# Self-attention with a pair's two heads in rows 0-48 and 64-112 of the stacked keys and queries

## The chip, the cores and the metric

The kernel runs on the 8 NeuronCores of one Trainium2 chip. Every core gets one of 2 batches and computes 256 of its 1024 rows of output; there is no exchange between cores, so each computes keys and values for all 1024 rows of its batch. The metric is the device time in microseconds of the slowest core. The engines of a core: TensorE (PE, with its weight loads PEld), VectorE (DVE), ScalarE (ACT), GpSimd (POOL), and SyncE (SP), which issues most transfers.

## The reference, cut to what matters

Two blocks in a row: a cross-attention to 64 context rows with modulated layer norms (layer 0), and a block of modulated layer norm, self-attention over 1024 rows, a second cross-attention to the same context, layer norm and a feed-forward of 1024 (layer 1). D is 256, there are 16 heads of 16, all in float32. The part that the change touches is the self-attention:

```
def mha(q_in, k_in, v_in, qw, qb, kw, kb, vw, vb, ow, ob):
    Q = (q_in @ qw + qb).reshape(Bq, Lq, H, DH)
    K = (k_in @ kw + kb).reshape(Bq, Lk, H, DH)
    V = (v_in @ vw + vb).reshape(Bq, Lk, H, DH)
    scores = jnp.einsum('bqhd,bkhd->bhqk', Q, K) / np.sqrt(DH)
    attn = jax.nn.softmax(scores, axis=-1)
    out = jnp.einsum('bhqk,bkhd->bqhd', attn, V).reshape(Bq, Lq, D)
    return out @ ow + ob
...
xn = ada_ln(x, t_emb, ln1_g, ln1_b, aff1_w, aff1_b)
x = x + mha(xn, xn, xn, ...)        # self-attention, L = 1024
x = x + mha(x, u, u, ...)           # cross-attention, 64 rows
```

## The kernel before, in words

**Engines and order.** The program is written by hand: each engine has its own list of instructions (`block.sync`, `block.gpsimd`, `block.tensor`, `block.vector`, `block.scalar`) and waits on semaphores. An engine's list runs strictly in the order in which it is written, SyncE's transfers too: a transfer whose wait is not yet satisfied holds all that are written behind it.

**Precision.** Queries and keys are split into a high part in the fast float32r format and a low part (the rest). A score is the sum of three products, high x high, low x high, high x low. They are had by one matrix product over stacked rows: `MOVED = (0, 1, 0)` says which part of the keys stands in each third of the stack `ka`, `MET = (0, 0, 1)` which part of the queries in that of `qm`. A pair of heads has 2 x 16 = `PAIR` = 32 rows in each third, so a stack is 96 rows (`MAX_ROW`). Row 96 holds ones in `ka` and the negated maximum of each query row in `qm`.

**Self-attention.** The 16 heads go in `NG` = 4 groups of `HG` = 4: two pairs, which `s` counts. ka holds 8 slots (group, s) of 1024 tokens. SyncE fills it by transfers from `qkT` in the core's own memory (`stack`, L291-L300): for each half of the tokens (`c`) and each group three transfers of 32 rows. The queries go from `q_masked` into qm (`queries`, L314-L320), three transfers for each group. q_masked is a copy of the queries `qoT` with the heads of one parity set to zero; ScalarE makes the high part (L1399-L1402) and VectorE the low part (L1159-L1162), each in two instructions. Thanks to the zeros a product over the pair's 96 rows gives the scores of one head alone.

A *unit* (`sa_scores`, L713) is one product of 128 queries of one head by 512 keys. 8 units make up the half of a group, 64 are all. Their results go in turn to three banks (`J_BANKS`); VectorE takes the negated maximum of each row (`sa_maximum`, L1168), which frees the bank. When a group's 16 units are done, VectorE joins the two halves (L1177), TensorE turns the maxima (L727), VectorE copies them (L1184), and SyncE writes them into row 96 of qm (L337, 8 pieces of 512 bytes). TensorE waits for that transfer (L830) before the group's first weights.

A *step* (L831-L856; 8 to a group, one for each block of 128 keys, 32 in all) is: two products of weights (`sa_weights`, L730), 97 rows, 128 keys by 512 columns, which are the two heads of a pair times 256 queries; the next two or three units of scores; and in every second step the attend blocks of two earlier steps (`sa_attend`, L738): for each of four heads a product of 128 x 32 values by 256 columns, whose outputs stand in four strips of 32 rows of one bank. In the profile each float32 product shows as two instructions, so two attend blocks are 16. ScalarE takes the exponential of each bank of weights (L1436), four banks in turn. The first 20 units (`EARLY`) are done ahead of step 0, interleaved with the projections of keys and values; unit 8 is the first that needs the keys of tokens 512-1023. Scores are used up in step 21.

**SyncE's list around it.** After the last transfer of layer 0: queries of group 0 (waits for the masks), keys of tokens 0-511 for groups 0 and 1, queries of group 1, the weight `w_soT`, keys of tokens 512-1023 for groups 0 and 1, queries of groups 2 and 3, keys of tokens 0-511 for group 2, the maxima of group 0, keys of tokens 512-1023 for group 2, keys of tokens 0-511 for group 3, the maxima of group 1, and so on (L322-L339).

**Fillers.** `keep_clock` (L589) is a product whose result nobody reads; it fills gaps of TensorE at a few places. Layer 0 uses ka too, with its own stack of 96 rows (`weights`, L529), and the feed-forward splits its hidden values into `h_parts` (L151), which lie in qm.

## Time and profile before

| what | value |
|---|---|
| median of 3 runs | 186.16 us (184.55 to 203.97) |
| the profiled execution, its own time | 184.93 us |
| its span (slowest core, core 3) | 183.1 us |
| spans of the 8 cores | 179.6 to 183.1 us |
| PE busy | 170.4 us, 93% |
| DVE busy | 111.2 us, 61% |
| ACT busy | 85.1 us, 46% |
| POOL busy | 41.3 us, 23% |
| scores L720, 64 products | 24.6 us of PE |
| weights L734, 64 products | 21.4 us of PE |
| attend L744, 256 instructions | 17.1 us of PE |
| maxima L1171, 64 | 40.4 us of DVE |
| exponentials L1436, 64 | 33.3 us of ACT |
| key transfers L299, 48 | 2.7 us from issue to landing |

All times are microseconds of one execution, counted from the first instruction of the core. Busy times of TensorE overlap (a product is counted until its modelled end), so the distance between starts tells more than a duration. An engine named SPq is SyncE's sequencer at work issuing a transfer; that is not counted as busy. "Idle before" names who released the engine.

### The profile page before, as it was taken

What the parts mean: (1) busy time and instruction counts of PE and PEld (TensorE: products, weight loads), DVE (VectorE), ACT (ScalarE), POOL (GpSimd) and SP (SyncE); (2) the same over time, 40 slices, a digit from 0 to 9 for tenths busy, and PEclk for the clock granted to TensorE, in tenths of its full rate; (3) what the DMA queues carried; (4) which work ended last, traced back from release to release, by engine and by line L of the source; (5) the groups of instructions that cost most, each with busy time, mean ns of one, the idle gap of its engine ahead of it and who ended that gap; (6) DMA issues with size and microseconds to landing.
All of it is one profiled execution on the core that took longest, in us unless ns stands there. A gap on an engine that the chain in (4) does not pass through costs nothing.

```text
span 183.1 us, 3098 instructions; the slowest of 8 cores (179.6 to 183.1 us)
## 1 busy us (share of the span) xinstructions
PE 170.4 (93%) x1187; PEld 116.3 (64%) x1187; DVE 111.2 (61%) x256; ACT 85.1 (46%) x177; POOL 41.3 (23%) x53
## 2 busy tenths in 40 slices
PE   6688979999899999999989999999989999999994
PEld 2244566667687686657866555656456567778993
DVE  2744996354343846847889897797840027293680
ACT  4004594703443335514225565757759732701820
POOL 1320669400000202006498001000330072005000
PEclk9999999999999999999999999999999999999999
DMA  6899876699000000598945715400000000000001
GB/s 100 264 266 348 288 185 161 164 290 235 17 0 4 0 2 0 120 213 188 218 96 140 231 37 150 165 6 0 0 4 0 2 5 0 0 0 4 0 0 57
DMA packets 7455, 18.12 MB, mean 99 GB/s; under 512 B 1456, under 2 KB 2064, under 8 KB 6928
## 3 DMA queue, kind: packets, MB, share of 16 engines
q1 hardware_dynamic: 7072, 15.76, 33.1%
q0 software_dynamic: 288, 2.10, 3.5%
q8 instruction: 9, 0.15, 0.3%
q10 hardware_dynamic: 80, 0.07, 0.1%
q14 instruction: 6, 0.05, 0.1%
HBM read 9.75 MB, written 0.26 MB: 55 GB/s over the span
## 4 chain that ended last, share of the span: by engine, by line
PE 76%; DVE 11%; DMA 6%; ACT 2%; issue 2%; SPq 1%; DVEq 0%; ACTq 0%
PE ps L744 8%; PE ps L734 8%; PE ps L720 7%; PE ps L507 7%; PE ps L519 6%; DMA w_ada<-in_w_ada 4%; PE ps L962 4%; PE ps L575 4%; DVE negmax_half L1171 4%; PE ps L972 3%; PE ps L565 2%; PE ps L548 2%; PE ps L584 2%; PE ps L768 2%; PE ps L501 2%
## 5 line engine op out<-in xcount | busy, mean ns | idle before, releaser
L1171 DVE TENSOR_REDUCE negmax_half<-ps 128x1 f32<-128x512 f32 x64 | 40.4, 683 | 9.4 <-PE ps L720 9.2
L1436 ACT ACTIVATE probs<-ps 128x512 f32<-128x512 f32 x64 | 33.3, 603 | 15.7 <-PE ps L734 15.4
L720 PE MATMUL ps<-ka,qm 96*128 96x512 f32 x64 | 24.6, 448 | 0.9 <-DMA ka<-qkT 0.4
L734 PE MATMUL ps<-qm,ka 97*128 97x512 f32 x64 | 21.4, 420 | 0.0
L744 PE MATMUL ps<-probs,w_ada 128*32 128x256 f32 x256 | 17.1, 385 | 0.0
L353 POOL TENSOR_TENSOR rstd<-spread,minus_half 128x4 f32<-128x4 f32 (+1 forms) x6 | 5.2, 867 | 52.7 <-DVE spread L1015 39.1
L720 PEld LDWEIGHTS ps<-ka,qm 96*128 96x128 f32 x64 | 12.0, 188 | 7.8 <-DVE negmax_half L1171 3.8
L1319 ACT ACTIVATE probs<-ps 128x512 f32<-128x512 f32 x16 | 8.5, 598 | 13.2 <-PE ps L540 13.2
L734 PEld LDWEIGHTS ps<-qm,ka 97*128 97x128 f32 x64 | 10.7, 189 | 4.8 <-issue 2.8
L1033 DVE TENSOR_REDUCE negmax<-ps 128x16 f32<-128x1024 f32 x8 | 9.7, 1222 | 6.4 <-PE ps L519 6.1
L519 PE MATMUL ps<-kbd,qkT 128*128 128x512 f32 x48 | 12.1, 397 | 1.4 <-DVE qkT L1025 1.4
L519 PEld LDWEIGHTS ps<-kbd,qkT 128*128 128x128 f32 x48 | 8.7, 188 | 4.4 <-issue 2.7
L1309 ACT ACTIVATE qkT<-ps,small 128x512 fp32r<-128x512 f32 x8 | 5.5, 685 | 12.7 <-PE ps L507 12.7
L744 PEld LDWEIGHTS ps<-probs,w_ada 128*32 128x32 f32 x256 | 6.7, 109 | 7.3 <-ACT probs L1436 3.2
L599 PE MATMUL ps<-xT 128*128 128x512 f32 x8 | 7.8, 1101 | 1.4 <-DVE xT L1091 1.4
L367 POOL TENSOR_TENSOR x_tok<-x_tok,bc 128x512 f32<-128x512 f32 (+1 forms) x5 | 8.5, 1707 | 2.0 <-PE ps L762 1.4
L1303 ACT ACTIVATE xT<-ps,ada_b,ada_a 128x512 f32<-128x512 f32 x8 | 5.8, 771 | 5.5 <-PE ps L501 5.5
L1190 DVE RECIPROCAL rec_g<-ps 128x8 f32<-128x8 f32 x4 | 0.8, 207 | 12.3 <-PE ps L753 12.3
L584 PE MATMUL ps<-w_sa,xT 128*128 128x256 f32 x32 | 8.2, 382 | 0.0
L428 POOL TENSOR_TENSOR w_ada<-w_ada,bc 128x256 f32<-128x256 f32 x8 | 5.7, 729 | 10.7 <-ACT w_ada L1330 10.7
L962 PE MATMUL ps<-w_kv,xT 128*128 128x128 f32 x64 | 7.6, 277 | 0.0
L575 PE MATMUL ps<-w_p,outT 128*128 128x256 f32 x32 | 7.6, 385 | 0.0
(173 smaller groups left out, 305.6 us busy)
## 6 DMA issues: line engine op xcount, KB each, us to landing
ka<-qkT SPq DMA_DIRECT2D x48, 128.0 KB, 2.7
w_ada<-in_w_ada SPq DMA_DIRECT2D x4, 512.0 KB, 8.3
qm<-probs SPq DMA_DIRECT2D x12, 128.0 KB, 2.5
x_tok<-in_x SPq DMA_DIRECT2D x2, 512.0 KB, 8.6
w_sa<-in_w_sa SPq DMA_DIRECT2D x1, 1024.0 KB, 16.6
w_ca<-in_w_ca SPq DMA_DIRECT2D x1, 1024.0 KB, 10.7
xT<-in_w POOLq DMA_DIRECT2D x1, 1024.0 KB, 7.3
xh<-in_w POOLq DMA_DIRECT2D x1, 1024.0 KB, 7.1
```

What stands on the lines that cost most here:

```text
L367: nc.gpsimd.tensor_tensor(rows, rows, bc[:, BROAD.index(name)].unsqueeze(1).to_broadcast([P, n, D]), ALU.add).then_inc(done, 1)
L507: last = nc.tensor.matmul(bank(c, 2 + o), w[:, d, o * P:(o + 1) * P], xT[:, d, c * CH:(c + 1) * CH], start=(d == 0), stop=(d == DB - 1))
L519: last = nc.tensor.matmul(bank(c, i % 2 * 2 + d), qkT[:, l, d, at:at + P], kbd[:, 0, r, d, :], start=(k == 0), stop=(k == len(PRODUCTS) - 1))
L575: last = nc.tensor.matmul(bank(c, 2 + i // 2)[:, i % 2 * D:(i % 2 + 1) * D], outT[:, d, at:at + P], w_p0[:, d, :], start=(d == 0), stop=(d ...
L584: last = nc.tensor.matmul(ps[:, SA_VALUE_BANKS[c][i // 2], i % 2 * D:(i % 2 + 1) * D], xT[:, d, at:at + P], w_sa[:, 2, d, :], start=(d == ...
L720: nc.tensor.matmul(job_bank(("scores", u)), qm[0:MAX_ROW, g, hp, s, i * P:(i + 1) * P], ka[0:MAX_ROW, 2 * g + s, h * CH:(h + 1) * CH], sta ...
L734: nc.tensor.matmul(ps[:, T_BANKS[u % len(T_BANKS)], :].rearrange("p (e n) -> p e n", e=2), ka[0:MAX_ROW + 1, 2 * g + s, kb * P:(kb + 1) * ...
L744: last = nc.tensor.matmul(ps[32 * j:32 * j + 32, PV_BANK, 0:OWN], v_grp[:, kb, g * HG + j, :], sa_probs[:, step % 4, j, :], start=(kb == 0 ...
L962: last = nc.tensor.matmul(ps[:, 2 * i + f // 4, f % 4 * P:(f % 4 + 1) * P], w_1[:, d, f * P:(f + 1) * P], x2T[:, d, i * P:(i + 1) * P], st ...
L1033: nc.vector.tensor_reduce(negmax[:, c, i, :], ps[:, k:k + 2, :].rearrange("p d (h k) -> p (d h) k", k=LK), AX.X, ALU.max, negate=True).the ...
L1171: nc.vector.tensor_reduce(negmax_half[:, h, g, n:n + 1], job_bank(("scores", u)), AX.X, ALU.max, negate=True).then_inc(sa_job_taken, 1)
L1436: nc.scalar.activation(to, ps[:, T_BANKS[u % len(T_BANKS)], :], ACT.Exp, scale=SCALE).then_inc(sa_exp_done, 1)
```

## The change

Every head gets rows of its own. The two heads `e` of a pair stand in rows 64e to 64e+47, as three parts of 16 rows, and row 64e+48 holds the ones and the maxima. A product over these 48 rows gives one head's scores without any zeros, so q_masked and its four instructions go, and qm is half as large.

- `key_stack` replaces `stack` for the self-attention: six transfers of 16 rows in place of three of 32 for each half of the tokens and each group. Layer 0 keeps `stack` with 32 rows.
- `queries` reads qoT itself: six transfers of 16 rows in place of three of 32 for each group. It waits for the high and low queries, not for the masks.
- The maxima of a group go in two transfers, four rows of maxT_g into each of rows 48 and 112; all waits for them count 32 for 16. The ones take two transfers, the second (`fill_ones(0)`) behind the queries of group 1, as layer 0 uses row 48.
- The units of a half group are reordered so that the two heads of a pair follow one another (`e = n % 2`).
- `sa_weights` becomes four products for each step, 49 rows by 256 columns, for s and e in turn. The two heads go to two banks and the two pairs to the halves of a bank; the heads' places in `probs` follow.
- h_parts moves from qm to slots 4-7 of ka. `keep_clock` reads 128 rows of pick and maxT in place of 96 rows of pick and ka.

```
-MAX_ROW = len(MOVED) * PAIR
+STACK = len(MOVED) * PAIR
+HALF = P // 2
+MAX_ROW = len(MOVED) * DH
...
-        qm = sb("qm", [NG, 2, DB, OWN], F32R)
+        qm = sb("qm", [NG, DB, OWN], F32R)
...
+            def fill_ones(e):
+                at = e * HALF + MAX_ROW
+                sp.dma_start(ka[at:at + 1].bitcast(F32).rearrange("r a (q n) -> r (a q) n", n=NP * L // P),
+                             ones[:]).then_inc(ones_in, 16)
+
+            def key_stack(c, groups):
+
+                for g in groups:
+                    for part, ready in enumerate((k_high, k_low)):
+                        sp.wait_ge(ready[c], DB)
+                        for r, l in enumerate(MOVED):
+                            if l == part:
+                                tokens = slice(c * CH, (c + 1) * CH)
+                                for e in range(2):
+                                    to, at = e * HALF + r * DH, g * PAIR + e * DH
+                                    sp.dma_start(ka[to:to + DH, g * DB:(g + 1) * DB, tokens].bitcast(F32),
+                                                 qkT[at:at + DH, l, :, tokens].bitcast(F32)).then_inc(ka_in[c][g], 16)
...
             def queries(g):
-                for part in range(2):
-                    sp.wait_ge(q_masks[part], 2)
+                for part, ready in enumerate((sq_high, sq_low)):
+                    sp.wait_ge(ready, DB)
                     for r, l in enumerate(MET):
                         if l == part:
-                            sp.dma_start(qm[r * PAIR:(r + 1) * PAIR, g].bitcast(F32),
-                                         q_masked[g * PAIR:(g + 1) * PAIR, part]).then_inc(qm_in[g], 16)
+                            for e in range(2):
+                                to, at = e * HALF + r * DH, g * PAIR + e * DH
+                                sp.dma_start(qm[to:to + DH, g].bitcast(F32),
+                                             qoT[at:at + DH, l].bitcast(F32)).then_inc(qm_in[g], 16)
 
             queries(0)
-            stack(0, range(2), k_high, k_low)
+            key_stack(0, range(2))
             queries(1)
+            fill_ones(0)
...
                 sp.wait_ge(sa_job_taken, JOB["maxima", g] + 1)
-                to = qm[MAX_ROW:MAX_ROW + 1, g].bitcast(F32).rearrange("r e s (q n) -> r (e s q) n", n=P)
-                sp.dma_start(to, maxT_g[0:UNITS, g % 2, :].bitcast(F32)).then_inc(sa_max_in[g % 2], 16)
+                for e in range(2):
+                    at = e * HALF + MAX_ROW
+                    to = qm[at:at + 1, g].bitcast(F32).rearrange("r s (q n) -> r (s q) n", n=P)
+                    sp.dma_start(to, maxT_g[e * UNITS // 2:(e + 1) * UNITS // 2, g % 2, :].bitcast(F32)).then_inc(
+                        sa_max_in[g % 2], 16)
...
             def sa_scores(u):
                 g, h, n = UNIT[u]
-                hp, s, i = n // (2 * OB), n // OB % 2, n % OB
+                s, i, e = n // (2 * OB), n // 2 % OB, n % 2
+                at = e * HALF
...
-                nc.tensor.matmul(job_bank(("scores", u)), qm[0:MAX_ROW, g, hp, s, i * P:(i + 1) * P],
-                                 ka[0:MAX_ROW, 2 * g + s, h * CH:(h + 1) * CH], start=True,
+                nc.tensor.matmul(job_bank(("scores", u)), qm[at:at + MAX_ROW, g, s, i * P:(i + 1) * P],
+                                 ka[at:at + MAX_ROW, 2 * g + s, h * CH:(h + 1) * CH], start=True,
                                  stop=True).then_inc(sa_job_full, 1)
...
-            def sa_weights(g, kb, s):
-                u = (g * TB + kb) * 2 + s
-                if u >= len(T_BANKS):
-                    pe.wait_ge(sa_exp_done, u - len(T_BANKS) + 1)
-                nc.tensor.matmul(ps[:, T_BANKS[u % len(T_BANKS)], :].rearrange("p (e n) -> p e n", e=2),
-                                 ka[0:MAX_ROW + 1, 2 * g + s, kb * P:(kb + 1) * P], qm[0:MAX_ROW + 1, g, :, s, :], start=True,
-                                 stop=True).then_inc(sa_st_full, 1)
+            def sa_weights(g, kb):
+
+                for s in range(2):
+                    for e in range(2):
+                        u = (g * TB + kb) * 2 + e
+                        rows = slice(e * HALF, e * HALF + MAX_ROW + 1)
+                        if s == 0 and u >= len(T_BANKS):
+                            pe.wait_ge(sa_exp_done, u - len(T_BANKS) + 1)
+                        done = nc.tensor.matmul(ps[:, T_BANKS[u % len(T_BANKS)], s * OWN:(s + 1) * OWN],
+                                                ka[rows, 2 * g + s, kb * P:(kb + 1) * P], qm[rows, g, s, :], start=True,
+                                                stop=True)
+                        if s == 1:
+                            done.then_inc(sa_st_full, 1)
...
-            dve.wait_ge(sq_low, DB)
-            for hp in range(2):
-                nc.vector.tensor_scalar(q_masked[:, 1, hp], qoT[:, 1].bitcast(F32), even_mask[:, hp:hp + 1], None,
-                                        ALU.mult).then_inc(q_masks[1], 1)
...
-            act.wait_ge(sq_high, DB)
-            for hp in range(2):
-                nc.scalar.activation(q_masked[:, 0, hp], qoT[:, 0].bitcast(F32), ACT.Copy,
-                                     scale=even_mask[:, hp:hp + 1]).then_inc(q_masks[0], 1)
```

## Rows read from the trace of the kernel before

**Rows 1.** The page's chain of waits, shares of the span by engine.

```profile
PE 76%; DVE 11%; DMA 6%; ACT 2%; issue 2%; SPq 1%; DVEq 0%; ACTq 0%
```

**Rows 2.** Windows, groups 0, 1, 3: length, PE, PEld, DVE, ACT, POOL, clock, DMA, GB/s.

```profile
97.57:110.68 13.11, 12.98 (x85) 7.23 (x84) 11.87 (x22) 8.37 (x16) 2.66 (x4) 1.00 0.53 150
110.68:123.60 12.92, 12.92 (x104) 7.58 (x100) 10.47 (x19) 8.65 (x17) 0.20 (x1) 1.00 0.33 106
...
136.10:147.50 11.40, 11.40 (x115) 6.52 (x114) 1.12 (x6) 8.81 (x18) 0.00 (x0) 1.00 0.00 1
```

**Rows 3.** Timeline, two steps: start, length in us, engine, line, what, count.

```profile
108.53 0.63 PE L734 MATMUL ps<-qm,ka 97*128 97x512 f32 x2
109.00 0.75 PE L720 MATMUL ps<-ka,qm 96*128 96x512 f32 x2
109.68 1.07 PE L744 MATMUL ps<-probs,w_ada 128*32 128x256 f32 x16
...
112.86 1.07 PE L744 MATMUL ps<-probs,w_ada 128*32 128x256 f32 x16
...
108.10 2.06 ACT L1436 ACTIVATE probs<-ps 128x512 f32<-128x512 f32 x4 [1.54 <-PE ps L734]
...
108.50 2.48 DVE L1171 TENSOR_REDUCE negmax_half<-ps 128x1 f32<-128x512 f32 x4 [0.31 <-PE ps L720]
```

**Rows 4.** Timeline of SyncE's queue, from the queries to the maxima of group 0.

```profile
72.86 2.95 SPq L319 DMA_DIRECT2D qm<-probs  x3
75.85 3.81 SPq L299 DMA_DIRECT2D ka<-qkT  x6
79.70 1.82 SPq L319 DMA_DIRECT2D qm<-probs  x3
...
83.02 3.81 SPq L299 DMA_DIRECT2D ka<-qkT  x6
...
90.59 1.92 SPq L299 DMA_DIRECT2D ka<-qkT  x3
95.56 0.78 SPq L337 DMA_DIRECT2D qm<-maxT_g  x1
```

**Rows 5.** Issue times by line: ns min/median/max, first and last start.

```profile
L299 SPq DMA_DIRECT2D ka<-qkT x48: 585/588/1724, 21.5 to 110.3; - x48
...
L337 SPq DMA_DIRECT2D qm<-maxT_g x4: 685/695/777, 95.6 to 133.9; - x4
...
L344 SPq DMA_DIRECT2D out<-x_tok x2: 332/337/342, 178.4 to 181.0; - x2
```

**Rows 6.** Chain of waits, 78 to 98 us: start, length, what.

```profile
84.35 2.89 DMA ka<-qkT
```

**Rows 7.** Timeline of the high and low queries.

```profile
70.62 0.84 ACT L1397 ACTIVATE qoT<-ps,small 128x256 fp32r<-128x256 f32 x2 [4.04 <-PE ps L695]
...
73.48 0.87 DVE L1156 SCALAR_TENSOR_TENSOR qoT<-ps,small,qoT 128x256 fp32r<-128x256 f32 x2
```

**Rows 8.** Timeline at the first weights and at the start of group 3.

```profile
97.57 0.70 PE L734 MATMUL ps<-qm,ka 97*128 97x512 f32 x2
...
133.94 0.69 SPq L337 DMA_DIRECT2D qm<-maxT_g  x1
...
136.10 1.15 PE L734 MATMUL ps<-qm,ka 97*128 97x512 f32 x4
```

**Rows 9.** Core 7: window (columns as rows 2), timeline of L474; then the same, core 3.

```profile
13.00:15.00 2.00, 2.00 (x20) 1.67 (x22) 0.00 (x0) 1.22 (x2) 0.00 (x0) 0.50 1.07 304
...
14.45 0.95 PE L474 MATMUL ps<-w_ada,stems 128*32 128x128 f32 x16
...
14.38 0.66 PE L474 MATMUL ps<-w_ada,stems 128*32 128x128 f32 x16
```

**Rows 10.** Chain of waits: full-width products of 256 columns in float32.

```profile
65.16 3.70 PE ps L575 x16
```

More of the change, by code:

```diff
@@ L157, in build @@
         spreading = xh[:, QB:TB, :]
-        q_masked = probs[:, 0:NP // 2].rearrange("p a n -> p (a n)").rearrange("p (l e s n) -> p l e s n", l=2, e=2, s=DB)
         sa_probs = probs[:].rearrange("p a n -> p (a n)").rearrange("p (r j n) -> p r j n", r=4, j=HG)
@@ L591, in keep_clock @@
                 for _ in range(n):
-                    nc.tensor.matmul(ps[:, k, :], pick[0:MAX_ROW, 0, :], ka[0:MAX_ROW, 0, 0:CH], start=True, stop=True)
+                    nc.tensor.matmul(ps[:, k, :], pick[:, 0, :], maxT[:, 0, :], start=True, stop=True)
             pe.wait_ge(blank_made, 1)
@@ L825, in _ @@
             pe.wait_ge(vtx_step, 2)
-            pe.wait_ge(ones_in, 16)
+            pe.wait_ge(ones_in, 32)
             for c in range(NC):
@@ L829, in _ @@
             for g in range(NG):
-                pe.wait_ge(sa_max_in[g % 2], 16 * (g // 2 + 1))
+                pe.wait_ge(sa_max_in[g % 2], 32 * (g // 2 + 1))
                 for kb in range(TB):
                     step = g * TB + kb
-                    for s in range(2):
-                        sa_weights(g, kb, s)
+                    sa_weights(g, kb)
                     for u in step_units(step):
@@ L1170, in sa_maximum @@
                 dve.wait_ge(sa_job_full, JOB["scores", u] + 1)
-                nc.vector.tensor_reduce(negmax_half[:, h, g, n:n + 1], job_bank(("scores", u)),
+                at = n % 2 * UNITS // 2 + n // 2
+                nc.vector.tensor_reduce(negmax_half[:, h, g, at:at + 1], job_bank(("scores", u)),
                                         AX.X, ALU.max, negate=True).then_inc(sa_job_taken, 1)
```

31 lines of the change are left out of this document (15 added, 16 removed).

## The prediction, made before the changed kernel was run

> **What bounds the kernel now.** I read the chain of waits first. It is 76% TensorE [rows 1], so this kernel ends when TensorE's list of work ends; the question for each edit is what TensorE does at that place. The stage that the change rewrites is self-attention, and the busy times by group of four heads [rows 2] show it: 49.9 us from the first product of weights at 97.57 [rows 8] to 147.5, TensorE busy in nearly all of it. VectorE is close behind while there are scores to reduce (11.87 of 13.11 us in the first group, 10.47 of 12.92 in the second), and ScalarE is next in the last group (8.81 of 11.40).
>
> Inside a group the timeline repeats every two steps. One attend block starts at 109.68, the next at 112.86 [rows 3]: 3.18 us, in which TensorE runs four products of weights, four of scores (two every 0.47 us, 0.234 each, from the starts 108.53 and 109.00) and 16 instructions of attend (1.0 us), with about 0.2 us lost where the attend block begins and ends. Four maxima of VectorE in a row take 2.48 us, four exponentials of ScalarE 2.06 [rows 3]. So a faster TensorE could win at most 3.18 - 2.48 = 0.7 us per two steps while scores last, and less where VectorE has its other work.
>
> The second thing to read is SyncE's queue, which looks idle by its busy share and is not. Between the end of the query projection and the first weights it issues one transfer after another: three for each group's queries, three for each (half of the tokens, group) of keys [rows 4]. Six key transfers take 3.81 us of issue, 0.64 each; three query transfers 1.82, 0.61 each. The first weights wait for the transfer of the maxima issued at 95.56; before it the queue had 3.05 us of slack (90.59 + 1.92 = 92.51 against 95.56).
>
> **The change, part by part.**
>
> *Products in two row groups.* Scores: same count, 48 rows for 96; neighbours in order are now the two heads of a pair, one in rows 0-47, the other in 64-111, into different banks. Weights: 128 products of 256 columns for 64 of 512. The trace has no product on rows 64 and up. The nearest row is the attend block, whose four heads write four column strips: 16 instructions of 256 columns in 1.00 us, 63 ns each, where full-width float32 instructions of 256 columns take 3.70 / 16 = 231 ns [rows 3, 10]. So parts of the array do run side by side. If two row halves do too, two steps of weights cost 8 x 0.12 / 2 = 0.5 us (0.12 is half of the 0.234 of 512 columns) in place of 0.94 and scores about the same, in place of 0.94; TensorE then needs some 2.2 us for what took 3.18. If they do not, it is 8 x 0.12 = 0.96 for 0.94, no gain. Ends: nothing, or 1 us per two steps; I take the overlap, since the attend rows show it for the other axis. The Trainium skill ("TensorE: Matmul & The Clock Gate", Part 3) says that matmuls on distinct row groups run concurrently; the row bears out only its column half.
>
> What the loop gains is then set by VectorE, ScalarE and the transfer at a group's start. First group: 13.11 against 11.87 busy, at most 1.2. Second: at most 2.4. Third: the scores run out midway, and join, turn, copy and transfer then follow one another, so only its first half gains, half of the second's: about 1. Last: 11.40 us, of which ScalarE needs 8.8 and TensorE about 9.5, so 1.8. Together 6.4. Against that, the maxima of a group now go in two transfers, issued one behind the other: the rows show 0.69 us for one and 2.16 from issue at 133.94 to the product at 136.10 [rows 5, 8]. That adds 0.75 to a path that had no slack there, and little at the other boundaries, and that does not shorten when the two steps beside it do (0.3 each). Three boundaries at 0.9 us: 2.7. Net gain of the loop: **3.7 us** (from -1 to 6).
>
> *The masks.* Two ScalarE and two VectorE instructions go. ScalarE's end of the high queries is 70.62 + 0.84 = 71.46 [rows 7], and SyncE can start there, not at 72.86. The low queries end at 73.48 + 0.87 = 74.35; the masks of 0.9 us behind them leave VectorE's path to the low keys. Keys high still wait for the projection, which ends at about 74. The keys' transfers are behind the queries on the queue, so the 0.9 is worth nothing by itself.
>
> *SyncE's queue.* This carries the forecast. Each key transfer of 32 rows becomes two of 16 rows, each query transfer likewise, and there is one more row of ones. Does a transfer of half the rows issue in half the time? The rows say no: the transfer of the maxima, 8 pieces of 512 bytes, takes 685 to 777 ns to issue, a key transfer of 64 pieces 588, and the store of 128 rows 337 [rows 5]. The duration does not follow the size. Ends: 0.33 us (the store) and 0.78 (the longest maxima); I take 0.64 and 0.61 each, those of the same kind. The queue then reads:
> - queries of group 0, high: 71.46 + 4 x 0.61 = 73.9; wait for the low part, 74.35; two more: 75.6 (before: 75.85).
> - keys, tokens 0-511, groups 0 and 1: 12 x 0.64: 83.3. Group 0's last is issued at 78.8, the third of the six from 75.85 at 77.1 now: +1.7 us for the first score, and for all of TensorE behind it.
> - queries of group 1: 86.9; ones and w_soT: 88.2.
> - keys, tokens 512-1023, groups 0 and 1: 95.8. Group 0's are issued at 92.0 and land at 94; before, they were issued at 84.35 and landed 2.89 later, at 87.24, where the chain of waits already runs through them [rows 6]. TensorE stands still before unit 8 until 94: 6.7 us later than now.
> - queries of groups 2 and 3, 12 x 0.61: 103.2; keys of group 2, tokens 0-511: 107.0 (before 92.5).
> - maxima of group 0: 107.0 and 107.8, landing 2.0 after the second (95.56 to 97.57 before [rows 4, 8]): **109.8, 12.2 us later.**
> TensorE's own path to these maxima is 94 + (95.56 - 87.24) = 102.3, plus the switches below, so the queue is the later by about 4 us. 28 more issues x 0.62 = 17.5 us, less the slack of 3.05, the start 1.4 earlier and the wait of 0.9 before 83.02, is the same 12.2. Nothing covers this time: only 20 score units may run ahead of the weights, and their maxima end before. The keys of group 3 and the second half of group 2 are issued by 115.8, ahead of their use (steps 9 and up, after 120).
>
> *Clock.* TensorE has two idle stretches, 6 us before unit 8 and some 5 us before the weights. The granted clock was 0.50 on core 7 from 13 to 15 us, early on, where TensorE waits for the first inputs, and the same 16 instructions took 0.95 us there against 0.66 on core 3 at full clock [rows 9]. The filler products, which hold the clock now, are not enough for gaps of this length. The first part of the loop then runs at 1.2 GHz: two steps of 1.3 us take 2 x 2.2, so up to 2 us; I take **1.5** (0 to 2.5).
>
> *Free.* The keep-clock product reads 128 rows for 96 with the same columns: same time. The move of h_parts to ka's last slots, the order of the maxima's columns and of the heads in probs change no instruction. Mixed with full products, each early score in a row half may cost a switch as the attend blocks do (0.1 us each side, 12 units, 2.4 us), under the cover of the queue's 4 us; without that cover it would all show.
>
> Sum, against the profiled execution's own 184.93 (span 183.1): 184.9 + 12.2 + 1.5 - 3.7 = 194.9, say **195 us**. The median of the runs, 186.16, lies 1.2 above that execution.
>
> **The rivals.**
> - *No overlap of the row halves.* Same queue, no gain in the loop, the 0.75 at each boundary only partly hidden (1.0): 184.9 + 12.2 + 1.5 + 1 = 199.6. For it: no row shows two row halves at work. Against: the attend rows.
> - *Cheap issues (the other side: faster).* One mechanism: SyncE's issue of a 16-row transfer costs half, 0.32 us. Then the queue reaches the maxima no later than now, and the start stays at 97.6: 184.9 - 3.7 = 181.2. It decides below 0.45 us, where the queue passes the maxima at about 97. For it: the store's 337 ns. Against: the 8-piece transfer's 695. The Trainium skill ("DMA: Bandwidth & Descriptors", Issuing engines are not separate DMA queues) calls the sequencer's time to start a DMA "usually small relative to the DMA itself"; taken here, it would make the doubling free.
> - *In between*, 0.45 us an issue: keys of the second half land at 89.4, +2.2: 184.9 + 2.2 - 3.7 = 183.4, no change to be told.
> - *Worse than forecast.* Switches and a low clock together delay TensorE's own path from 94 beyond the queue (94 + 8.3 + 2.4 + up to 8 at half clock = 112), and the loop starts at 114: 203.
>
> **How the numbers follow.** Forecast 0.58, no overlap 0.17, worse 0.08: 0.83 slower. Cheap issues 0.09, in between 0.08. The range 189 to 202 holds the first two with their bounds (low: issues of 0.60, loop gain 5.5, no clock loss, 190; high: no overlap with 2.5 for the clock, 201) and leaves out the two light cases and most of the worst. About 2% is what a measurement of this kernel can tell from no change: faster 0.09, same 0.08, slower 0.83.
>
> **What would show it.** Key transfers on SyncE at 0.55 to 0.65 us each (the forecast) or near 0.3; the maxima of group 0 issued near 107; TensorE idle before the first score of tokens 512-1023 and before the first weights, at a clock of 0.5 in or behind the gap; products of weights of a pair starting within some 20 ns of one another, and two steps of 2.5 to 2.7 us bounded by VectorE. The forecast is wrong if the issue of half a transfer is cheap, or if the waits for the maxima do not move.

## The result, and the profile after

The changed kernel takes 215.31 us in the median of four runs (212.77 to 217.64), against 193.89 (184.55 to 203.97) for the kernel before in the same session. Every ratio, here and below, counts undisturbed executions alone, which leaves out two of the four of before (201.63 and 203.97): 213.6 against 185.4 us, a ratio of 1.152 [1.123, 1.181]. The medians of before in the later sessions were 184.8 to 185.9. The sign of the forecast was right, its size was not: 195 us, with a range to 202, meant about 9 us more; the kernel lost some 28.

The profiled execution took 214.44 us. The first thing to read is the spread of the cores (core, span, mean granted clock of TensorE), which was 179.6 to 183.1 us before:

```profile
core 0: 197.8 us, clock 0.931
core 1: 212.7 us, clock 0.831
```

The others lie between 200.6 and 210.3, at clocks of 0.862 to 0.898. Eight copies of one program on like data differ by 15 us, and their order is nearly that of their clocks. The page of the changed kernel (core 1) shows where: the granted clock in 40 equal slices of the span, in tenths (of before it is 9 in every slice):

```profile
PEclk9999999999999999955555555555556999999999
```

A 5 is half clock, 1.2 GHz: from about 91 us to 163. The windows of core 1 (length; busy time and count of PE, PEld, DVE, ACT, POOL; granted clock; DMA share; GB/s) show what TensorE did at the time:

```profile
85.00:90.00 5.00, 1.40 (x6) 0.70 (x4) 1.05 (x2) 0.60 (x1) 2.21 (x4) 1.00 0.55 128
90.00:95.00 5.00, 3.82 (x8) 2.12 (x9) 0.96 (x2) 0.00 (x0) 0.00 (x0) 0.61 0.51 94
...
115.00:120.00 5.00, 5.00 (x25) 2.65 (x26) 5.00 (x9) 3.59 (x7) 0.00 (x0) 0.50 0.84 228
...
155.00:160.00 5.00, 5.00 (x36) 2.75 (x34) 2.48 (x4) 2.45 (x5) 0.00 (x0) 0.50 0.02 3
165.00:170.00 5.00, 4.93 (x68) 2.62 (x59) 0.58 (x4) 4.29 (x10) 0.65 (x1) 1.00 0.00 0
```

In 85 to 90 TensorE is busy for 1.40 of 5 us, and the clock falls behind it. That was forecast. What was not is the next 70 us: TensorE is busy for 4.98 to 5.00 of every 5 us from 95 on, and the clock stays at 0.50 until 163, some 3 us after the last scores. Core 6 did the same. On the other six cores the clock came back while scores were still being made, 9 us (core 0) to 28 us (core 5) after the first weights. At half clock the loop is bound by TensorE alone; VectorE and ScalarE are each busy for half of the time.

One idle stretch is not among the forecast's two, the one before the first score. On core 0 (start, length, what, count, and in brackets the wait before):

```profile
83.02 0.70 PE L745 MATMUL ps<-ka,qm 48*128 48x512 f32 x3 [3.26 <-issue]
```

It is 2.0 to 3.3 us on the eight cores, 0.4 to 0.8 in the kernel before, and behind it the clock fell for some 3 us on six of them, at 80 to 84 us. The stretch before the keys of tokens 512-1023 is 3.2 to 4.8 us, where 6 were forecast.

The long gap on core 1 has the cause that the forecast named. SyncE's queue on core 1 (start, length, transfers), to be read beside [rows 4]:

```profile
68.86 4.01 SPq L339 DMA_DIRECT2D qm<-qoT  x6
72.92 7.70 SPq L319 DMA_DIRECT2D ka<-qkT  x12
...
85.61 8.17 SPq L319 DMA_DIRECT2D ka<-qkT  x12
93.82 7.36 SPq L339 DMA_DIRECT2D qm<-qoT  x12
101.22 3.80 SPq L319 DMA_DIRECT2D ka<-qkT  x6
107.37 1.41 SPq L360 DMA_DIRECT2D qm<-maxT_g  x2
```

Twelve half-size key transfers take 7.70 us, 0.64 each, as six of full size took 3.81. The chain of waits runs through the queue's issues, one behind the other, from 71.75 to 88.84, and then:

```profile
88.84 2.29 DMA ka<-qkT
91.18 0.79 PE ps L745
```

So the first product on the second half of the tokens starts at 91.18. On core 1 of the kernel before it started at 84.55: 6.6 us later, where 6.7 were forecast ([rows 6] are of core 3, and the cores of one execution differ by up to 3 us there). The queue is through with its list at 105.02 on core 1, and at 109.66 on core 0 (its queries begin at 72.01 there). The maxima go at 107.37 on core 1: 2.35 us after the queue is free, so on this core they wait for TensorE's own list, which runs at half clock. On core 0 they go at 109.71, right behind the queue.

In milestones (us; first transfer of the maxima, first weights, last attend instruction, span; the loop is the time from the first weights to the last attend instruction):

| core, kernel | maxima | weights | last attend | loop | span |
|---|---|---|---|---|---|
| 1, before | 92.8 | 94.8 | 144.4 | 49.6 | 180.6 |
| 1, after | 107.4 | 113.4 | 176.7 | 63.3 | 212.7 |
| 0, before | 92.7 | 94.7 | 144.3 | 49.6 | 180.4 |
| 0, after | 109.7 | 112.3 | 161.9 | 49.6 | 197.8 |

Core 1 divides cleanly. The queue, from the old issue of the maxima to its own new end: 105.0 - 92.8 = **12.2 us**. The maxima behind TensorE's slow list: 107.4 - 105.0 = 2.4. From the maxima to the weights: 6.0 for 2.0, 4.0, TensorE's list again. The loop: **+13.7**. The rest: -0.2. Sum 32.1 = 212.7 - 180.6.

### The profile page after: what moved, and what is told of

Read it like the earlier page. It is cut to its first block, busy times and chain, and to the rows that moved or that the text cites. A ratio compares the mean times of both kernels' runs of the same rounds, so it can differ in the third digit from the quotient of the medians.

```text
span 212.7 us, 3263 instructions; the slowest of 8 cores (197.8 to 212.7 us)
## 1 busy us (share of the span) xinstructions
PE 195.5 (92%) x1251; PEld 123.7 (58%) x1251; DVE 110.0 (52%) x254; ACT 84.1 (40%) x175; POOL 41.4 (19%) x53
## 4 chain that ended last, share of the span: by engine, by line
PE 74%; DVE 9%; SPq 8%; DMA 3%; ACT 2%; issue 2%; POOL 1%; DVEq 0%; ACTq 0%; POOLq 0%
PE ps L745 11%; PE ps L775 11%; PE ps L763 8%; PE ps L543 5%; SPq L319 5%; PE ps L992 3%; PE ps L599 3%; PE ps L1002 3%; PE ps L531 2%; DMA x_tok<-in_x 2%; PE ps L616 2%; PE ps L838 2%; SPq L339 2%; PE ps L589 2%; PE ps L608 2%
## 5 line engine op out<-in xcount | busy, mean ns | idle before, releaser
L745 PE MATMUL ps<-ka,qm 48*128 48x512 f32 x64 | 31.9, 677 | 6.8 <-DMA ka<-qkT 4.8
L775 PE MATMUL ps<-probs,w_ada 128*32 128x256 f32 x256 | 25.7, 540 | 0.0
L745 PEld LDWEIGHTS ps<-ka,qm 48*128 48x128 f32 x64 | 14.1, 291 | 18.3 <-DVE negmax_half L1198 7.2
L763 PEld LDWEIGHTS ps<-qm,ka 49*128 49x128 f32 x128 | 16.6, 276 | 9.6 <-issue 6.6
L763 PE MATMUL ps<-qm,ka 49*128 49x256 f32 x128 | 21.9, 413 | 0.1
L775 PEld LDWEIGHTS ps<-probs,w_ada 128*32 128x32 f32 x256 | 8.4, 139 | 10.6 <-ACT probs L1459 5.7
L608 PE MATMUL ps<-w_sa,xT 128*128 128x256 f32 x32 | 10.5, 462 | 0.0
L608 PEld LDWEIGHTS ps<-w_sa,xT 128*128 128x128 f32 x32 | 6.7, 223 | 3.2 <-issue 2.5
L479 POOL CAST qkT<-xh 128x2048 fp32r<-128x2048 f32 x1 | 1.9, 1889 | 30.8 <-PE ps L745 30.8
```

The costliest lines, as they stand in the source:

```text
L608: last = nc.tensor.matmul(ps[:, SA_VALUE_BANKS[c][i // 2], i % 2 * D:(i % 2 + 1) * D], xT[:, d, at:at + P], w_sa[:, 2, d, :], start=(d == ...
L745: nc.tensor.matmul(job_bank(("scores", u)), qm[at:at + MAX_ROW, g, s, i * P:(i + 1) * P], ka[at:at + MAX_ROW, 2 * g + s, h * CH:(h + 1) * ...
L763: done = nc.tensor.matmul(ps[:, T_BANKS[u % len(T_BANKS)], s * OWN:(s + 1) * OWN], ka[rows, 2 * g + s, kb * P:(kb + 1) * P], qm[rows, g, s ...
L775: last = nc.tensor.matmul(ps[32 * j:32 * j + 32, PV_BANK, 0:OWN], v_grp[:, kb, g * HG + j, :], sa_probs[:, step % 4, j % 2 * 2 + j // 2, : ...
```

## The experiments

Three theories stood after this. **A**: the gaps of the queue drop the clock, and products in row halves do not bring it back. **B**: queue and gaps are the whole cause; what form the products have plays no part. **C**: products in row halves lose the clock by themselves, gap or none.

**The queue alone.** The kernel before, its products untouched, each key and query transfer as two, the maxima as two, and the ones where the changed kernel has them.

```
-  sp.dma_start(ka[r*PAIR:(r+1)*PAIR, ...], qkT[g*PAIR:(g+1)*PAIR, ...])
+  for e in range(2):
+      to, at = r*PAIR + e*DH, g*PAIR + e*DH
+      sp.dma_start(ka[to:to+DH, ...], qkT[at:at+DH, ...])
```

> The kernel before, with each 32-row transfer of self-attention's keys and queries cut into two of 16 rows, the maxima of a group into two of four rows, and the ones sent twice: SyncE's list is as long as in the changed kernel, while the products keep their 96 and 97 rows and the masks stay. Theory A (the gaps let the clock fall, and the products on row halves do not bring it back while the loop lasts): the first weights start at 110 to 113 us as in the changed kernel, but the full-height products bring the clock back within about 5 us; spans 194 to 198, time 196 to 200 us. Theory B (the long queue with its gaps is the whole cause, the form of the products plays no part in the clock): the clock stays at half for 30 us and more on some cores as in the changed kernel; 208 us or more. Theory C (the products on row halves lose the clock by themselves, gap or not): as theory A here.

Measured: 202.85 us, ratio 1.097 [1.090, 1.104]: above the 196 to 200 of A and C, below the 208 of B. The weights start at 109.8 to 112.7 (in the changed kernel at 111.1 to 117.4). The windows of core 0 (columns as above), where TensorE waits for the maxima and then starts on the loop:

```profile
110.00:115.00 5.00, 2.34 (x6) 1.89 (x7) 0.69 (x2) 1.08 (x2) 1.54 (x2) 0.72 0.46 81
115.00:120.00 5.00, 5.00 (x21) 3.64 (x23) 3.84 (x8) 3.25 (x6) 0.00 (x0) 0.59 0.92 265
120.00:125.00 5.00, 4.97 (x44) 2.71 (x37) 4.49 (x10) 2.17 (x4) 0.00 (x0) 1.00 0.26 53
```

The clock falls in the gap and is back at full between 113.5 and 119.1 on every core, 4 to 6 us after the first weights, with full-height products behind it; in the changed kernel that took 9 to 49 us. The loop takes 51.0 to 51.7 us. So the transfers cost some 17 to 18 us, the clock's own losses around the gaps included, and B falls: much the same gaps with other products give the clock back soon. From the maxima to the weights it takes 2.55 us on core 0 for 1.98 before, and there the second transfer is what is waited for:

```profile
110.89 1.64 DMA qm<-maxT_g
112.66 1.19 PE ps L754 x2
```

**The products alone.** The changed kernel with as many key and query transfers as before, three for three; the maxima still go in two. It leaves out the right placing of the rows: heads are mixed and 16 rows hold old data, so every product has its size, but its output is not that of the attention. This holds for all kernels below that build on it.

```
-  for e in range(2):
-      to, at = e*HALF + r*DH, g*PAIR + e*DH
-      sp.dma_start(ka[to:to+DH, ...], qkT[at:at+DH, ...])
+  for to, n, l in ((0, PAIR, 0), (HALF, PAIR, 0), (PAIR, DH, 1)):
+      sp.dma_start(ka[to:to+n, ...], qkT[g*PAIR:g*PAIR+n, l, ...])
```

> The changed kernel's products (48 and 49 rows in two row halves, pairs of heads in turn) with the number of key and query transfers of before: three for a group and half of the tokens, of 32, 32 and 16 rows. The rows are not put where they belong (heads mixed, 16 rows filled once with layer 0's queries), so the scores are of wrong rows; every product, maximum and exponential has its full size. The maxima still go in two transfers. Theories A and B: no long gaps, weights start at 97 to 99 us, clock 1.0 throughout, two steps take 2.95 us at full clock, time 181 to 184 us, that is 1 to 3 us faster than before. Theory C: the clock falls to half inside the loop though it is entered warm; 195 us or more.

Measured: 194.96 us (190.73 to 200.2; before 184.81), ratio 1.040 [1.030, 1.051], where A and B had expected 181 to 184. The first weights start at 97.1 on core 6 and there is no gap ahead of them, but:

```profile
98.00:100.00 2.00, 1.64 (x11) 0.84 (x11) 2.00 (x4) 2.00 (x5) 0.19 (x1) 1.00 1.07 177
100.00:102.00 2.00, 1.90 (x8) 0.98 (x8) 2.00 (x4) 1.77 (x4) 0.00 (x0) 0.82 0.85 344
102.00:104.00 2.00, 2.00 (x17) 0.59 (x16) 1.38 (x3) 0.00 (x0) 0.00 (x0) 0.50 0.50 197
```

TensorE comes into the loop at full clock, is busy for 5.5 of these 6 us, and is at half clock from 101.3 on, 4 us after the first weights. Six cores of eight lost it so, 3.4 to 5.5 us after their first weights. Cores 4 and 7 kept the clock:

```profile
core 4: 181.8 us, clock 0.991
...
core 6: 188.9 us, clock 0.937
core 7: 181.8 us, clock 0.991
```

Core 4's loop takes 47.5 us, 2.1 less than before. C holds: the products lose the clock without the queue, though not on every core.

**Fillers in the gaps.** The changed kernel with full-height filler products where TensorE waits.

```
+  keep_clock(10, ...)          # before the first scores
+  if u == UNITS: keep_clock(26, ...)   # before the second half of the tokens
+  keep_clock(10, ...)          # before the first weights
```

> The changed kernel with filler products on full height in its gaps: 10 before the first score, 26 before the first score of tokens 512-1023, 10 before the first weights (0.23 us each). Theory A: the clock holds at 1.0 up to and through the loop on nearly all cores, the queue's delay stays (maxima of group 0 issued at 107 to 110 us), time 192 to 197 us. Theory B: the same if the clock is held, since the queue is the cause of the gap. Theory C: the clock falls in the loop nevertheless, 205 us or more.

Measured: 210.37 us in the median of five runs (207.79 to 213.79), against 184.81 for the kernel before, where A and B had expected 192 to 197. On core 0 the fillers do their work, and the loop undoes it:

```profile
90.00:95.00 5.00, 5.00 (x23) 4.13 (x23) 0.69 (x1) 0.34 (x1) 1.43 (x2) 1.00 0.65 140
...
115.00:120.00 5.00, 5.00 (x31) 2.61 (x32) 3.52 (x6) 2.03 (x4) 0.00 (x0) 0.50 0.96 272
```

The clock is 1.00 through the gap at 90 and 0.50 at the start of the loop, on all cores, for 10 to 31 us. C again.

**Two queues.** The changed kernel; up to the first weights, the transfers of each pair's second head go out from ScalarE.

```
-  for e in range(2): sp.dma_start(qm[...], qoT[...])
+  sp.dma_start(...)    # e = 0
+  act.dma_start(...)   # e = 1, between ScalarE's own steps
```

> The changed kernel with the transfers of the pairs' second heads (rows 64-111) up to the first weights issued by ScalarE, so that SyncE's list up to the maxima has as many issues as before (one more for the ones). Theories A and B: weights start at 98 to 102 us, clock 1.0, the loop 2 to 4 us shorter than before; time 182 to 187 us, all of the loss gone. If the issues of one queue were not the cause of the late start (for instance if the transfers' landing were), the start stays at 107 us or later and the time above 192. Theory C: 200 us or more.

Measured: 195.73 us in the median of four runs (192.55 to 200.7) against 184.81, between the 182 to 187 of A and B and the 200 of C. The first maxima go at 94.6 to 97.2 and the weights start at 98 to 100.5, where they started at 111 to 117: one queue's issue time was the delay of the start, since the same transfers, from two issuers, give it back. Seven cores still lost the clock in the loop; the spans are 183.5 to 190.8.

**One head's products in a row.** The kernel of the products alone; scores and weights of one head one after the other, so that neighbours lie in the same row half.

```
-  s, i, e = n // (2*OB), n // 2 % OB, n % 2
+  e, s, i = n // (2*OB), n // OB % 2, n % OB
```

> The kernel of e2 (products of 48 and 49 rows, before's number of key and query transfers, scores of wrong rows) with the four units and the two weights of one head in a row, as the kernel before orders them, so that neighbours lie in the same row half and (but for one in four) can't overlap. In e2 six of eight cores fell to half clock within 8 us of the first weights though they entered them warm. Theory C1 (what counts is how much of the array's height a product uses): the clock falls here too, on most cores, in the same place; spans 185 to 190. Theory C2 (what counts is that overlapping products leave the engine idle between pieces): TensorE is as continuously busy as in the kernel before, the clock stays at 1.0 on all cores, spans 182 to 185, two steps take 3.2 us.

Measured: 193.81 against 185.94, ratio 1.046 [1.035, 1.056]; five cores of eight lost the clock. Runs of the two halves still met and overlapped for the most part: on core 4, which kept the clock, the loop takes 47.8 us, 47.5 in the kernel of the products alone. So this run told nothing apart.

**Fillers in the loop.** The kernel of the products alone with two full-height products of 256 columns ahead of the weights, in the first six steps.

```
+  if g*TB + kb < 6:
+      for e in range(2):
+          nc.tensor.matmul(ps[:, bank, 0:OWN], pick[:, 0, :], maxT[:, 0, 0:OWN], ...)
```

> The kernel of e2 with two full-height filler products of 256 columns ahead of the weights of each of the steps 0 to 5 (0.12 us each, into banks that the weights then overwrite). If the fall of the clock at the loop's start is what e2 lost, all cores stay at 1.0, the loop takes 47.5 to 49 us on all of them as on cores 4 and 7 of e2, spans 181 to 184, time 183 to 186. If something else made e2's unprofiled runs (190 to 200 us) slow, the time stays at 190 or more.

Measured: 186.24 against 185.94, ratio 1.006 [1.002, 1.010]. The windows of core 0, at the place where core 6 fell above:

```profile
96.00:100.00 4.00, 4.00 (x22) 2.57 (x22) 2.94 (x5) 1.71 (x4) 2.51 (x3) 1.00 0.78 148
100.00:105.00 5.00, 4.90 (x42) 2.83 (x41) 4.10 (x8) 2.93 (x6) 0.00 (x0) 1.00 0.57 226
```

The loop runs at full clock on all cores and takes 48.3 us. With 12 added products this kernel is 6 us faster by the ratios (9 by the medians) than without them, and within 1% of the kernel before. The loop gains 1.3 of 49.6. The start loses 2.6 us on core 0, 1.5 of them ahead of the maxima and 1.1 between the maxima and the first product of the loop (3.1 for 2.0). Nothing waits for a transfer there; the chain runs through TensorE's own list, scores and fillers in turn, to the loop:

```profile
96.84 0.66 PE ps L618 x2
97.50 0.24 PE ps L766 x2
```

**Both fillers in the changed kernel**, gaps and loop:

```
+  keep_clock(10), keep_clock(26), keep_clock(10)   # as above
+  two 256-column products a step, steps 0 to 5     # as above
```

> The changed kernel with fillers in its gaps (as e3) and in the steps 0 to 5 (as f2): the clock should hold throughout, so that only the longer queue and the overlap of products are left. Weights start at 110 to 113 (15 to 18 us later than before), loop 47.5 to 49 (before 49.6), spans 194 to 198, time 195 to 199 us: the forecast of 195 was then right but for its term for the clock. If the clock is not the rest of the loss, the time stays above 205.

Measured: 203.67 against 185.94, ratio 1.095 [1.085, 1.106]. The cores of its profile:

```profile
core 0: 201.3 us, clock 0.949
...
core 3: 194.3 us, clock 1.000
```

This is above the 195 to 199 that was expected if the clock held, and below the 205 if it was not the cause. Cores 2, 3, 4, 5 and 7 are the forecast's case without its term for the clock, the queue in full and no loss of clock: their spans are 194.1 to 197.7 us. The forecast without that term is 193.4 us, a span of 191.6, so that up to 6 us of its miss are not the clock's. On core 7, the slowest of the five, they are 3.4 in the start (113.2 for 109.8) and 2.5 in the loop (48.4 for 45.9, which is 49.6 less the gain of 3.7). Cores 0, 1 and 6 lost the clock for 14 us, from 112 to 115 on, all the same, so that the two fillers a step were not enough here.

**Two queues and the loop's fillers.** The two edits together, in the changed kernel.

```
   act.dma_start(...)                            # second heads, as in the two queues
+  two 256-column products a step, steps 0 to 5
```

> The kernel of e4 (second heads' transfers from ScalarE's queue) with the fillers of f2 in the steps 0 to 5. Weights start at 98 to 100 (before 94 to 97.6), loop 47.5 to 49, clock 1.0: time 184 to 188 us, level with the kernel before or up to 2% slower; it would be faster only if the start came below 97.

Measured: 187.12 against 185.94, ratio 1.009 [1.005, 1.012], clock 1.00 throughout. With both causes taken away, 1.6 of the 28 us are left, though 12 products more are done.

What about the products loses the clock? Two readings were left: **C1**, that 48 rows of 128 drive too little of the array, and **C2**, that the pairs finish early and TensorE idles more.

**One half only.** The kernel of the products alone, with all of them in rows 0 to 48, none side by side.

```
-  rows = slice(e*HALF, e*HALF + MAX_ROW + 1)
+  rows = slice(0, MAX_ROW + 1)
```

> The kernel of e2 with every product of scores and weights reading rows 0-47 or 0-48 (the scores of the second heads are those of the first, so they are wrong): same count, height and columns as e2, but all in one row half, so that no two can overlap. f1 left most of the overlap in place and did not tell the two causes apart; this one has none. Theory C1 (a product of 48 rows counts for little, whatever its neighbours): TensorE is continuously busy as in the kernel before, and the clock falls at the start of the loop on most cores all the same; spans 186 to 195. Theory C2 (it is the time left idle by the overlap): the clock stays at 1.0 on all cores, two steps take 3.2 us, spans 183 to 186.

Measured: 226.71 against 185.07, ratio 1.227 [1.224, 1.230]. The windows of core 3:

```profile
100.00:102.00 2.00, 2.00 (x14) 1.69 (x14) 1.52 (x3) 1.79 (x4) 0.56 (x1) 1.00 1.01 173
102.00:104.00 2.00, 2.00 (x10) 1.41 (x8) 2.00 (x4) 1.86 (x5) 0.00 (x0) 0.77 0.74 311
110.00:120.00 10.00, 10.00 (x53) 5.74 (x53) 4.68 (x9) 3.47 (x7) 0.53 (x1) 0.50 0.32 100
```

TensorE has no idle time, and the clock falls at 103 and stays at 0.50 through the loop, on all eight cores, which lie within 221.3 to 223.6. In two of the three other executions one core of eight kept the clock; its span was 188.6 and 189.1 us, the others' 221.1 to 225.3. So idle time is not needed for the loss (against C2 alone). That it is the height (C1) is the likely reading and is not fully shown: this kernel also has twice as many products of weights, of half the columns, and no run took the height alone.

**Half the columns.** The kernel before, full height, with 256 columns of scores and weights where it has 512.

```
-  ka[0:MAX_ROW, 2*g + s, h*CH:(h + 1)*CH]
+  ka[0:MAX_ROW, 2*g + s, h*CH:h*CH + OWN]
```

> The kernel before (96 and 97 rows, all its transfers) with scores and weights of 256 columns for 512 (half of the scores and weights are left out; the maxima and exponentials keep their full size): full-height products that leave TensorE about as much idle time as the overlap does. Theory C1: the clock stays at 1.0, loop some 47 us, spans 177 to 181. Theory C2: the clock falls within 8 us of the first weights on most cores, spans 183 or more.

It leaves out half of the scores and weights. Measured: 183.25 us in the median of four runs (179.57 to 183.86), 185.07 for the kernel before. Windows of core 1:

```profile
96.00:98.00 2.00, 1.54 (x10) 0.97 (x8) 2.00 (x5) 0.97 (x2) 2.00 (x4) 1.00 0.59 138
98.00:100.00 2.00, 1.79 (x8) 1.21 (x8) 2.00 (x4) 2.00 (x6) 1.87 (x2) 1.00 0.89 210
...
102.00:104.00 2.00, 2.00 (x19) 0.95 (x12) 0.72 (x2) 0.00 (x0) 0.00 (x0) 0.50 0.90 377
```

With full height and a part of the work gone, the clock fell too on seven cores, for 7 to 17 us; core 0 kept it, and its span is 173.4 us. So less busy time loses the clock as well (C2), and neither reading holds alone.

**The second transfer of the maxima from ScalarE**, on the two queues with fillers:

```
-  for e in range(2): sp.dma_start(qm[e*HALF + MAX_ROW ...], maxT_g[...])
+  sp.dma_start(...)                  # e = 0
+  act.dma_start(...)                 # e = 1, behind key_stack(0, 2)
```

> The kernel of f4 with the second transfer of each group's maxima issued by ScalarE beside SyncE's, not behind it. In f2 and f4 the first weights come 3.1 us after the first maxima transfer is issued, before 2.0. If the second transfer behind the first is what costs that, the first weights come 2.3 us after it and the boundaries of groups shrink by up to 0.7 us each: time 184.5 to 186 us, level with the kernel before. If it is not, the time stays at 187.

Measured: 196.27 against 185.07, ratio 1.054 [1.052, 1.057]. Timeline and windows of core 0:

```profile
96.93 0.73 SPq L360 DMA_DIRECT2D qm<-maxT_g  x1
98.64 1.16 ACTq L1482 DMA_DIRECT2D qm<-maxT_g  x1
101.28 0.47 PE L762 MATMUL ps<-maxT,pick 128*128 128x256 f32 x2 [1.03 <-DMA qm<-maxT_g]
```

```profile
100.00:102.00 2.00, 0.97 (x8) 0.62 (x8) 0.31 (x1) 0.00 (x0) 0.72 (x2) 1.00 0.67 120
102.00:104.00 2.00, 2.00 (x14) 1.31 (x10) 1.29 (x2) 1.09 (x3) 0.57 (x1) 0.55 0.23 42
```

The transfer stands behind three key transfers on ScalarE's queue and goes 1.7 us after SyncE's. TensorE waits 1.03 us for it, in the bracket of the third row, and every core loses the clock, between 100.1 and 104.5. One us of wait goes with 9 us of time. The run was made to take away the 1.1 us between the maxima and the weights, which were put down to the second transfer; as the chain above shows, they are TensorE's own list.

**The same, with the maxima ahead of the keys on ScalarE, and three fillers before the weights:**

```
+  send_maxima(0)
   key_stack(0, 2)
-  send_maxima(0)
+  keep_clock(3, ...)          # TensorE, before the loop
```

> The kernel of g3 with ScalarE's transfer of the first maxima moved ahead of its three transfers of group 2's keys, and three more fillers ahead of the weights. In g3 that transfer was issued 1.7 us after SyncE's, TensorE stood idle for 1.0 us before the first weights, and the clock fell on all cores, though the loop has its fillers. If it was the short wait that tipped the clock, it holds here, the first weights come 2.3 us after the first maxima transfer (f4: 3.1), and the time is 184.5 to 186.5 us, level with the kernel before. If the clock falls as in g3, the cause is in ScalarE's transfers inside the loop, and the time stays above 192.

Measured: 188.44 against 185.34, ratio 1.017 [1.012, 1.023], where 184.5 to 186.5 was expected. The clock is at full all through the loop. So ScalarE's transfers inside the loop, which are in this kernel too, are not what lost it; whether the shorter wait or the three fillers hold it, this run does not part. From the maxima to the loop it takes 3.8 us where 2.3 were expected: TensorE is busy without a break from 92 to 104 us on core 0, with the 3.1 us of its list and 0.7 for the three fillers. None of the complete versions beats the kernel before.

## Why the prediction was wrong

**The step that failed** is the term for the clock, "I take 1.5 (0 to 2.5)". On the core that sets the time it is 2.4 + 4.0 before the loop, less about 0.6 to 1.1 for the second transfer of the maxima and the switches, and 13.7 + 2.1 in it (63.3 us where full clock takes 47.5, as on core 4 of the products alone): 21 us. That is nearly all of the 22.1 us by which core 1's 32.1 exceed the forecast's 12.2 + 1.5 - 3.7 = 10.0. The working took the clock as something that the gaps take away and that "the first part of the loop" gives back, as it does within 4 to 6 us when products of full height follow (the queue alone). In the changed loop it came back 9 to 49 us after the first weights, on two cores not before the scores had ended, and without any gap it is lost all the same. On core 0 the term was right in the loop (49.6 us for 47.5); the slowest core sets the time. The Trainium skill ("TensorE: Matmul & The Clock Gate", Part 1) says that the gate sets the clock by how busy TensorE has been of late; a kernel of 10.00 busy us in 10.00 at a clock of 0.50, in the windows of the one-half kernel, does not agree with that if busy is read as the profile's busy time, and the measurement decides.

**The queue's step held.** An issue of half the rows costs what a full one costs: 0.64 us a key transfer, 0.61 a query transfer. From the first query transfer to the end of the queue's list the working has 35.5 us (71.46 to 107.0), and the cores took 36.2 to 37.7, before 19.6 to 20.2. The end moved by 14.7 us on core 1 (90.3 to 105.0) and by 13.4 to 18.7 on all, for the forecast's 14.5 (92.5 to 107.0). The maxima go 17.0 us later on core 0, where SyncE waits for the low queries (5.30 us for six issues) and starts 3 us after core 1. That the division of core 1 gives the same 12.2 as the forecast is in part luck: the forecast's 12.2 holds 0.8 for the second transfer of the maxima, and its list alone gives 11.4 (95.56 to 107.0). The first weights, forecast 12.2 us later, came 17 to 23 us later. The rule of the Trainium skill ("DMA: Bandwidth & Descriptors", Issuing engines are not separate DMA queues), by which issue time is usually small beside the transfer, would have made the doubling free. For one transfer the trace agrees, 0.58 us of issue beside 2.3 from issue to landing; for a list of them it misleads, as they stand in line: with 28 more issues the maxima went 12 to 17 us later in the kernel of the queue alone. Its other half holds, that a second issuer saves just this time: with two queues the weights start at 98 to 100.5 for 111 to 117. The rivals "cheap issues" and "in between" are out.

**"The queue is the later by about 4 us"** held on some cores and not on others. Core 0 sends the maxima 0.05 us behind the queue. Core 1 is 2.35 us beyond it, and its weights start 3.6 us after the forecast 109.8, since TensorE's list up to there runs at half clock. Cores 2 to 4 start at 116.7 to 117.4. The rival "worse" had this mechanism and its place (a start at 114), but had the loop at full clock but for its first part: 203.

**Do row halves run side by side?** They do. The timeline of core 0 of the changed kernel, at full clock (start, length, what, count, and in brackets the wait before):

```profile
128.95 1.07 PE L775 MATMUL ps<-probs,w_ada 128*32 128x256 f32 x16
...
130.29 0.40 PE L745 MATMUL ps<-ka,qm 48*128 48x512 f32 x2
130.53 0.40 PE L763 MATMUL ps<-qm,ka 49*128 49x256 f32 x4
130.77 0.39 PE L745 MATMUL ps<-ka,qm 48*128 48x512 f32 x1
131.47 0.50 PE L745 MATMUL ps<-ka,qm 48*128 48x512 f32 x1 [0.32 <-DVE negmax_half L1198]
```

Two scores of 512 columns take 0.24 us (130.29 to 130.53) where one took 0.234 [rows 3]. The rival "no overlap" is out too. But **the loop's gain of 3.7** came to 2.1 without fillers and 1.3 with them. The next attend block starts at 131.90: two steps take 2.95 us, against the 2.5 to 2.7 of the forecast and 3.18 before. The last row says why: the fourth score waits 0.32 us until VectorE's maximum frees one of three banks, and the attend block stands behind it in TensorE's order. The third and the fourth score do not overlap, and take 1.13 us (130.77 to 131.90) where the first two took 0.24. Two engines that wait for one another in turn need more than the 2.48 us of the slower one, and the forecast took its busy sum for the bound. Nor did the last group, which has no scores, gain its 1.8: on core 4 of the products alone it gained 0.4, with TensorE busy for 11.04 of 11.10 us. Four products of weights between full-height ones take 0.43 us there, where the working had 0.25:

```profile
142.09 0.43 PE ps L767 x4
```

**The switches** were half as dear as they are. Core 4 of the products alone, early scores between full-height products:

```profile
95.89 0.50 PE L618 MATMUL ps<-maxT,pick 128*128 128x512 f32 x1
96.32 0.50 PE L749 MATMUL ps<-ka,qm 48*128 48x512 f32 x1
96.75 0.50 PE L618 MATMUL ps<-maxT,pick 128*128 128x512 f32 x1
```

They start 0.43 us apart; the same alternation in the kernel before, all of full height, was 0.23. A switch costs 0.2 us, two a unit, where the forecast had 0.1 each side, if the whole difference is the switch's. The Trainium skill ("TensorEngine Tiling (Array Packing)", Key Properties) says that a change of tiling mode drains TensorE, and the spacing agrees. In the changed kernel they lie under the queue on cores 0 and 6 and are part of TensorE's slow list on the others. Without the long queue they account for the 1.1 us from the maxima to the loop (six at 0.2 us), and the likely cause of the 1.5 ahead of the maxima, which no run isolates. The second transfer of the maxima costs 0.7 of issue (1.41 for two), for which 0.75 was taken; on the way to the weights it showed as 0.6 us in the kernel of the queue alone, and not at all where TensorE's own list is the longer.

The masks, the clock keeper's product and the place of h_parts, which the forecast had free, were not run by themselves; behind the loop the division of core 1 leaves no time for them (-0.2 us), and ahead of it they are not told apart. The forecast's start of the queue 1.4 us earlier did not show in general: the first query transfer went at 68.9 to 72.7 us on the eight cores, before at 70.6 to 72.9.

## What to carry to other kernels

A TensorE that is busy all the time in the profile can still lose its clock, when its products use fewer rows and are more in number; look at the granted clock slice by slice before and after any change of a product's height, and check the cores one by one, since they fall apart before the median does. Splitting a transfer in two cost a full issue on its queue, 0.6 us for 16 rows as for 32: count the issues between the last producer and the first consumer. And a saving on TensorE is worth nothing if it turns into idle time at a place where the clock is held by so little.

## What the runs showed of the hardware that I had not expected

- TensorE at 2.00 of 2.00 and 10.00 of 10.00 us busy, with scores and weights of 48 and 49 rows, sat at 1.2 GHz from at most 5 us into the loop to its end on all eight cores of the profiled execution; full-height products brought the clock back 4 to 6 us after the first weights in the kernel of the queue alone. Two full-height products a step, 12 in all, held it at 2.4 GHz for a loop of 48 us where the loop was entered at full clock without a wait; behind the waits of the long queue three cores of eight lost it in spite of them.
- Whether the clock is lost differs by core: in the kernel of the products alone cores 4 and 7 kept the clock and six did not; in the changed kernel the loop took 49.6 us on core 0 and 63.3 on core 1. A wait of 1.03 us at the start of such a loop, on core 0, went with the loss on all eight.
- What quantity the chip counts stays open. The runs show that less busy time alone can lose the clock, and that busy TensorE with half-height products can lose it too; they do not show the quantity, nor why the clock came back after 10 us at half clock on core 0 of the changed kernel and after 72 on core 1.
